# Summing a gate's products by accumulated transposes and a selector matmul

**Profiler page.** One profiled execution on the slowest core, in us unless ns is written; L12 is line 12 of the kernel. 1 busy time (PEld: TensorE's weight loads), 2 busy tenths in 40 slices (PEclk: granted clock), 3 DMA queues, 4 the chain that ended last, 5 costly groups with the idle time before them and its releaser, 6 DMA issues.

```text
span 858.4 us, 13598 instructions
## 1 busy us (share of the span) xinstructions
PE 785.3 (91%) x4955; PEld 696.7 (81%) x4955; DVE 599.8 (70%) x867; ACT 425.0 (50%) x492; POOL 538.1 (63%) x301
## 2 busy tenths in 40 slices
PE   5599999789999999997899999997889989999887
PEld 3258999768888889997788888896778889788777
DVE  7894153859999963128499999734876667788563
ACT  4001343368888855432678888543354324364421
POOL 2501485479999987873699999975443608437900
PEclk9699999999999999999899999998999999999998
DMA  7300354242212214552412211244300534302300
GB/s 308 110 0 2 111 184 148 74 110 60 53 37 64 84 37 151 192 185 90 121 37 52 59 37 37 111 151 163 111 1 1 185 117 172 122 2 74 111 19 37
DMA packets 19634, 79.79 MB, mean 93 GB/s; under 512 B 3585, under 2 KB 4481, under 8 KB 19329
## 3 DMA queue, kind: packets, MB, share of 16 engines
q1 hardware_dynamic: 18448, 73.47, 26.2%
q10 hardware_dynamic: 1136, 5.64, 1.8%
HBM read 65.72 MB, written 0.79 MB: 77 GB/s over the span
## 4 chain that ended last, share of the span: by engine, by line
PE 69%; DVE 20%; issue 3%; POOL 3%; ACT 3%; DMA 1%; SPq 0%; DVEq 0%; ACTq 0%; POOLq 0%
PE ps L491 19%; PE ps L248 11%; PE ps L250 11%; PE ps L249 11%; PE ps L482 10%; DVE ohD L1084 2%; PE ps L344 2%; DVE ru L1394 2%; PE ps L391 2%; DVE upd L1154 1%; PE ps L462 1%; POOL fold L980 1%; DVE msg L1151 1%; DVE stat L1053 1%; DVE tmp L1272 1%
## 5 line engine op out<-in xcount | busy, mean ns | idle before, releaser
L962 POOL TENSOR_TENSOR wL<-wraw,wH 128x1536 fp32r<-128x1536 f32 x71 | 250.6, 3534 | 176.8 <-ACT wH L728 176.6
L980 POOL TENSOR_TENSOR fold<-prod 128x512 f32<-128x512 f32 x192 | 244.0, 1274 | 19.5 <-DVE prod L1205 6.5
L1205 DVE TENSOR_TENSOR prod<-ps,qT 128x1024 f32<-128x1024 f32 x192 | 225.8, 1216 | 9.8 <-ACT ps L796 5.3
L796 ACT ACTIVATE ps<-ps,bcol 128x1024 f32<-128x1024 f32 x192 | 208.6, 1088 | 46.4 <-PE ps L482 46.0
L491 PE MATMUL ps<-fold,eye 128*128 128x256 f32 x768 | 197.5, 381 | 0.4
L491 PEld LDWEIGHTS ps<-fold,eye 128*128 128x128 f32 x768 | 145.3, 190 | 29.8 <-POOL fold L980 2.1
L482 PE MATMUL ps<-sel,lhs 128*128 128x512 f32 x384 | 156.3, 490 | 6.7 <-DVE prod L1205 4.6
L728 ACT CAST wH<-wraw 128x1536 fp32r<-128x1536 f32 x71 | 104.8, 1478 | 38.9 <-PE ps L250 38.7
L248 PE MATMUL ps<-wH,hTH 128*128 128x256 f32 x384 | 110.0, 286 | 3.6 <-DVE hTL L1068 2.8
L249 PE MATMUL ps<-wL,hTH 128*128 128x256 f32 x384 | 109.6, 285 | 0.0
L250 PE MATMUL ps<-wH,hTL 128*128 128x256 f32 x384 | 109.5, 285 | 0.0
(11 more groups left out here) (211 smaller groups left out, 1529.3 us busy)
## 6 DMA issues: line engine op xcount, KB each, us to landing
wraw<-in_weights SPq DMA_DIRECT2D x71, 768.0 KB, 4.3
lhs<-qgH SPq DMA_DIRECT2D x32, 96.0 KB, 2.9
lhs<-qgL SPq DMA_DIRECT2D x32, 96.0 KB, 2.5
lhs<-hgH SPq DMA_DIRECT2D x14, 192.0 KB, 2.7
lhs<-hgL SPq DMA_DIRECT2D x14, 192.0 KB, 3.2
arow<-in_att ACTq DMA_DIRECT2D x3, 768.0 KB, 4.0
arow<-in_att ACTq DMA_DIRECT2D x1, 2048.0 KB, 7.2
qT<-in_qT SPq DMA_DIRECT2D x1, 1536.0 KB, 8.5
```

The source lines that it names most:

```text
L796: act.activation(z, z, ACT.Sigmoid, bias=bcol[:, 12 + ft:13 + ft]).then_inc(S("sig_ready"), 1)
L962: pool.tensor_tensor(wL[:, i % SPL, :], wraw[:, i % RAW, :], f(wH[:, i % SPL, :]), ALU.subtract)\
L980: pool.tensor_tensor(fold[:, s, :], prod[:, s, 0:CH // 2], prod[:, s, CH // 2:CH], ALU.add)\
L1205: dve.tensor_tensor(prod[:, k % PR, :].rearrange("p (l n) -> p l n", n=NB), banks(2 * (k % ZR), 2).rearrange("p (l n) -> p l n", n=NB), q. ...
```

**Timings so far.**

- time, median of three runs: 860.62 us
- time of the profiled execution: 860.19 us
- its span: 858.4 us
- first and last reduction of the gates: 186.0 us, 554.6 us
- busy in the span: PE, DVE, ACT, POOL: 91%, 70%, 50%, 63%
- the same in the 80 us from 220 us, within the first gate: 80.00, 78.39, 65.48, 76.55 us
- granted TensorE clock in that stretch, share of full speed: 1.00

**Task.**

```python
hg = jnp.einsum('bnf,gf->bng', h3, Wg[:, :F])          # h3: 8 graphs x 32 nodes x 768
qg = jnp.einsum('blf,gf->blg', q, Wg[:, F:]) + bg      # q:  8 graphs x 64 tokens x 768
attn = jax.nn.sigmoid(hg[:, :, None, :] + qg[:, None, :, :])
qi = jnp.einsum('bnlf,blf->bnf', attn, q)              # sum over the 64 tokens
alpha = jax.nn.sigmoid(... h3 ... qi ... + bq)
hn = alpha * jnp.tanh(qi) + (1.0 - alpha) * h3
```

**Patch.** A folded chunk is now summed by four fp32 transposes of 128x128 that accumulate in PSUM (the data is the stationary operand, the identity the moving one), so that a feature tile ends as a square with four tokens times 32 nodes on partitions. After four chunks ScalarE copies two such squares to `accT` in SBUF, TensorE multiplies each by a 128x32 selector, which sums the four tokens and turns it back, and VectorE copies the 64 columns to `th`. Chunk 11 of each 12 is not folded: TensorE takes it from `prod` with eight transposes, and VectorE waits for that reduction before it writes that `prod` buffer again.

```diff
+UNF = CPB - 1
+NF = CPB - 1
...
-                def reduce(c, k):
+                def reduce(c, gb, k):
...
-                    pe.wait_ge(S("fold_ready"), c + 1)
-                    for s in range(2):
-                        m = pe.matmul(ps[:, 6 + k // GC % 2, ft % 2 * 256:ft % 2 * 256 + 256], identity,
-                                      fold[:, k % PR, s * 256:(s + 1) * 256],
-                                      start=half == 0 and s == 0, stop=half == 1 and s == 1)
+                    if kb == UNF:
+                        pe.wait_ge(S("mul_ready"), c + 1)
+                        src = prod[:, k % PR, :]
+                    else:
+                        pe.wait_ge(S("fold_ready"), gb * NF + (kb + 1))
+                        src = fold[:, k % PR, :]
+                    n = src.shape[-1] // P
+                    for s in range(n):
+                        m = pe.matmul(ps[:, 6 + k // GC % 2, ft % 2 * P:(ft % 2 + 1) * P],
+                                      src[:, s * P:(s + 1) * P], identity, start=half == 0 and s == 0,
+                                      stop=half == 1 and s == n - 1, is_transpose=True)
                     m.then_inc(S("red_done"), 1)
+                def gather(grp, par):
+                    pe.wait_ge(S("acc_copied"), grp + 1)
+                    for v in range(2):
+                        m = pe.matmul(ps[:, 6 + par, 256 + v * NB:256 + (v + 1) * NB], accT[:, par, v * P:(v + 1) * P],
+                                      bcol[:, 48:48 + NB], start=v == 0, stop=True, skip_group_check=True)
+                    m.then_inc(S("qi_mm"), 1)
...
+                        j = k // GC - 2
+                        if k % GC == 0 and (j >= 0 or not first_pair):
+                            gather(b0 * 3 + j, j % 2)
...
+                def copy_sums(red, par):
+                    act.wait_ge(S("red_done"), red)
+                    act.copy(accT[:, par, :], ps[:, 6 + par, 0:256]).then_inc(S("acc_copied"), 1)
...
-                for k in range(CPB):
+                for k in range(NF):
                     folds(base + k, k, k >= PR)
...
                     if wait:
-                        dve.wait_ge(S("fold_ready"), c - PR + 1)
+                        kb = (k - PR) % CPB
+                        if kb == UNF:
+                            dve.wait_ge(S("red_done"), c - PR + 1)
+                        else:
+                            gb = b + (g * B - (k % CPB < PR))
+                            dve.wait_ge(S("fold_ready"), gb * NF + (kb + 1))
...
-                    dve.wait_ge(S("red_done"), red)
-                    dve.tensor_reduce(th[:, 2 * q:2 * q + 2, bass.ds(b * NB, NB)], ps[:, 6 + par, :]
-                                      .rearrange("p (f l n) -> p f n l", l=8, n=NB), AX.X, ALU.add)\
-                       .then_inc(S("qi_ready"), 1)
+                    dve.wait_ge(S("qi_mm"), grp + 1)
+                    dve.tensor_copy(th[:, 2 * q:2 * q + 2, bass.ds(b * NB, NB)], ps[:, 6 + par, 256:256 + 2 * NB]
+                                    .rearrange("p (f n) -> p f n", n=NB)).then_inc(S("qi_ready"), 1)
...
-                        grp = (k - 7) // GC
-                        if k % GC == GC - 1 and (grp >= 0 or not first_pair):
+                        j = (k - 9) // GC
+                        if k % GC == 1 and (j >= 0 or not first_pair):
```

More of the change, by code:

```diff
@@ L94, in build @@
         mask = alloc(ctx, "mask", [P, 2, NT, N])
-        bcol = alloc(ctx, "bcol", [P, 48])
+        bcol = alloc(ctx, "bcol", [P, 48 + NB])
         dinv = alloc(ctx, "dinv", [P, NT])
@@ L150, in build @@
         th = alloc(gate, "th", [P, KT, N])
+        accT = alloc(gate, "accT", [P, 2, 256])
         gate.close()
@@ L206, in build @@
                 eyeR_ready zsel_step zsel_ready zero_step ones_ready colsum_mm cntT_mm mask_ready deg_ready sdeg cn_ready qT_ready qg_hi qg_lo
-                rel_hi rel_lo root_mm root_sum root_h h2_ready hg_hi hg_lo sel_ready lhs_q lhs_c0 lhs_c1 lhs_c2 lhs_in lhs_in1 z_ready sig_ready mul_ready fold_ready red_done
+                rel_hi rel_lo root_mm root_sum root_h h2_ready hg_hi hg_lo sel_ready lhs_q lhs_c0 lhs_c1 lhs_c2 lhs_in lhs_in1 z_ready sig_ready mul_ready fold_ready red_done acc_copied qi_mm
                 qi_ready qi_hi qi_lo blend_ready row_copied arg_ready th_ready alpha_ready hn_ready hn_hi hn_lo hnT x_res x_ready arow1_in arow2_in brow_in xb_ready
@@ L474, in _ @@
                 pe.wait_ge(S("sel_ready"), 1)
+                pe.wait_ge(S("ld_bcol"), 16)
                 def args(c, k, ring):
@@ L484, in args @@
                     m.then_inc(S("z_ready"), 1)
-                def reduce(c, k):
-                    ft, half = (k % CPB) // 2, k % 2
-                    pe.wait_ge(S("fold_ready"), c + 1)
-                    for s in range(2):
-                        m = pe.matmul(ps[:, 6 + k // GC % 2, ft % 2 * 256:ft % 2 * 256 + 256], identity,
-                                      fold[:, k % PR, s * 256:(s + 1) * 256],
-                                      start=half == 0 and s == 0, stop=half == 1 and s == 1)
-                    m.then_inc(S("red_done"), 1)
+                def reduce(c, gb, k):
+                    kb = k % CPB
+                    ft, half = kb // 2, k % 2
+                    if kb == UNF:
[9 more added lines that the diff above has]
+                                      stop=half == 1 and s == n - 1, is_transpose=True)
+                    m.then_inc(S("red_done"), 1)
+                def gather(grp, par):
[4 more added lines that the diff above has]
+                    m.then_inc(S("qi_mm"), 1)
                 def pair(c0, b0, pairs, first_pair, last_pair):
@@ L510, in pair @@
                                 pe.wait_ge(S("qi_ready"), b0 * 3 + (r // GC - 1))
-                            reduce(c0 + r, r % (2 * CPB))
+                            reduce(c0 + r, b0 + r // CPB, r % (2 * CPB))
                 def lhs_count(i):
@@ L527, in _ @@
                 pair(base + 6 * CPB, g * B + 6, 4 * g + 3, False, True)
+                gather(g * B * 3 + 22, 0)
                 for r in range(2 * CPB - LAGR, 2 * CPB):
-                    reduce(base + 6 * CPB + r, r)
+                    reduce(base + 6 * CPB + r, g * B + 7, r)
+                gather(g * B * 3 + 23, 1)
                 for half, b_pair in enumerate(((h2H, h2L), (qiH, qiL))):
@@ L788, in _, with sigmoids @@
                 base = g * B * CPB
-                with act.Fori(0, B) as b:
-                    for k in range(CPB):
-                        c = b * CPB + (base + k)
-                        ft = k // 2
+                def copy_sums(red, par):
+                    act.wait_ge(S("red_done"), red)
+                    act.copy(accT[:, par, :], ps[:, 6 + par, 0:256]).then_inc(S("acc_copied"), 1)
+                def sigmoids(c0, first_pair):
+                    for k in range(2 * CPB):
+                        c, ft = c0 + k, k % CPB // 2
                         act.wait_ge(S("z_ready"), c + 1)
@@ L796, in _ @@
                         act.activation(z, z, ACT.Sigmoid, bias=bcol[:, 12 + ft:13 + ft]).then_inc(S("sig_ready"), 1)
+                        j = k // GC - 2
+                        if k % GC == 0 and (j >= 0 or not first_pair):
+                            copy_sums(c0 + GC * (j + 1), j % 2)
+                sigmoids(base, True)
+                with act.Fori(1, B // 2) as bp:
+                    sigmoids(bp * (2 * CPB) + base, False)
+                copy_sums(base + 8 * CPB - GC, 0)
+                copy_sums(base + 8 * CPB, 1)
                 act.wait_ge(S("qi_ready"), 3 * B * (g + 1))
@@ L1207, in mul, with sums @@
                                       q.unsqueeze(2).broadcast_to([P, 32, NB]), ALU.mult).then_inc(S("mul_ready"), 1)
-                def sums(b, q, red, par):
-                    dve.wait_ge(S("red_done"), red)
-                    dve.tensor_reduce(th[:, 2 * q:2 * q + 2, bass.ds(b * NB, NB)], ps[:, 6 + par, :]
-                                      .rearrange("p (f l n) -> p f n l", l=8, n=NB), AX.X, ALU.add)\
-                       .then_inc(S("qi_ready"), 1)
+                def sums(b, q, grp, par):
+                    dve.wait_ge(S("qi_mm"), grp + 1)
+                    dve.tensor_copy(th[:, 2 * q:2 * q + 2, bass.ds(b * NB, NB)], ps[:, 6 + par, 256:256 + 2 * NB]
+                                    .rearrange("p (f n) -> p f n", n=NB)).then_inc(S("qi_ready"), 1)
                 def graph_pair(c0, b0, first_pair):
@@ L1218, in graph_pair @@
                         mul(c0 + k, k, b0 + k // CPB, not (first_pair and k < PR))
-                        grp = (k - 7) // GC
-                        if k % GC == GC - 1 and (grp >= 0 or not first_pair):
-                            sums(b0 + grp // 3, grp % 3, c0 + GC * (grp + 1), grp % 2)
+                        j = (k - 9) // GC
+                        if k % GC == 1 and (j >= 0 or not first_pair):
```

(7 more changed lines are left out.)

**Forecast.** VectorE was to take the lead from TensorE in the gates, at 15.8 us a graph with its wait. Saving 2 us over 14 graphs and 1.8 us at two gate ends, about 3.6 us in all, gave 857 us, range 849 to 867.

**Effect.** The edit cost 0.75% of the run time.

The changed kernel took 865.91 us (median of five runs, 865.48 to 869.17), the kernel before 860.62 us. The ratio is 1.0075, with a 95% interval of 1.0053 to 1.0096: slower, where 857 us was forecast. The profiled execution took 869.17 us, with a span of 867.3 us.

The account below looks back on a forecast made before the run.

Parts of the forecast that it names:

- the transposes would gain 1.8 us: Gates, per graph: four transposes take 0.47 us in place of 0.86, VectorE leads at about 14.1 us, 1.8 us gained.
- The stall: Once a graph VectorE stands still until TensorE has reduced the unfolded chunk: 1.7 us after the copy done meanwhile.
- its four terms: VectorE's wait once a graph: 0.46 us arguments, 0.95 us eight transposes, 0.3 us ends and signals, 0.2 us TensorE late.
- the price of the copies: On VectorE in the gates, the 680 ns sum becomes a 64-column copy of an estimated 0.15 us, three a graph.
- 1.12 to 1.15 us for a product: VectorE's cost of each of a graph's 12 products, reckoned from the profile before.
- The strongest way to the other side: VectorE's products cost 1.20 us, the stall 2 us: 16.8 us a graph, about 870 us; chance of slower 0.26.
- its two savings: 0.15 us less a graph, 2 us at 14 places, and 1.8 us at two gate ends; about 3.6 us in all.
- the 0.9 us forecast: At each gate's end the last fold and sum go, transposes, copy and selector come: about 0.9 us less.

**Why the prediction was wrong.**

The prediction had the mechanism and got the sign wrong by the size of two terms, the copies above all. It took a graph, of 12 chunks and so 12 products on VectorE, and said that VectorE would pace it and that the transposes would gain 1.8 us. Most of that would go back, because chunk 11 is not folded: once a graph VectorE must wait until TensorE has reduced it, ahead of product 14, the third of the next graph. That made 15.8 us a graph against about 15.9 us. Measured were 16.82 us against 15.96 us.

**The main cause.** The stall at the unfolded chunk costs more than the transposes gain. VectorE waited for those transposes 14 times, 22.9 us in all. With a fourth product buffer, which takes that wait away, the kernel took 843.8 us and not 865.9 us. With all chunks folded, the transposes alone, it took 847.9 us, 12 us less than the kernel before, so that the unfolded chunk, as it was put in, costs 18 us; with the unfolded chunk alone and the old sums it took 896.2 us, 37 us more than the kernel before. The two halves of the change pull against each other, and the second wins.

**The stall, as predicted but for a little.** From the end of one product to the start of the next the prediction had 1.85 us, with the copy of the sums in it (its four terms, 0.46, 0.95, 0.3 and 0.2 us, add up to 1.91 us). Measured were 2.03 us (248.58 to 250.61 us). When the product ended, TensorE was still busy for 0.48 us with the reduction of the chunk before, which came behind the selector matmul (the prediction had 0.2 us for coming late). Then came 0.46 us of arguments, 0.89 us of transposes, and 0.2 us of signals, for which it had estimated 0.3 us. TensorE's program order makes the stall: when it reduced the unfolded chunk two steps sooner and the copies came one product later, the kernel took 844.0 us with no buffer more.

**The step that failed: the price of the copies.** The prediction gave each copy of 64 columns 0.15 us, an estimate for which the kernel before had no row. Two copies a graph cost 0.47 us each, from the end of a product to the start of the next: 0.16 to 0.18 us of waiting for the selector matmul, 0.22 us of copy, and the rest before the next product starts. That wait was not foreseen. The selector matmul stands behind arguments that one product releases, the copy stands behind the next product, 1.13 us later, and arguments, selector matmul and signals took 1.3 us. Where VectorE does not wait, its instructions overlap at their ends by 0.08 us or so, and this is what the prediction's 1.12 to 1.15 us for a product and 0.15 us for a copy stood on. An instruction that waits gives up that overlap on both sides: four products took 4.62 us to their end, where 4 x 1.14 us is 4.56 us. In sum a graph is 3 x 4.62 + 2 x 0.47 + 2.03 = 16.83 us; the prediction's terms give 15.8 us, and the missing 1.0 us is the copies (0.6 us), the lost overlap (0.2 us) and the stall (0.2 us).

The copies are not the whole of it. Put one product later, a copy cost 0.13 us from its start to the next product, about as forecast, and a graph still took 16.28 us and the kernel 865.3 us: the stall then had no copy in it and was as long as before, 1.98 us from product to product.

**The strongest way to the other side** was named with two parts, products of 1.20 us whose ends nothing hides and a stall of 2 us, and put at 16.8 us a graph and 870 us. The stall was 2.03 us and the graph 16.82 us, but the rest of that agreement is luck: within a group products followed each other every 1.13 us, and what made up for it was the wait at the copies.

**The sum over the gates.** The prediction counted 14 graphs, and its two savings, 2 and 1.8 us, make 3.8 us rather than the 3.6 us that it took. In the first gate the changed kernel started product 14 at 200.61 us, the kernel before at 200.35 us: until then the gain nearly paid for the first stall. Six graphs then cost 4.7 us (100.5 against 95.9 us), and the ten products after them took 0.6 us less than before. The ends of the gates brought the 0.9 us forecast (from the start of the last product to the first cast of the result 4.5 us, before 5.4 us). So the first gate is 3.5 us longer and the second 3.2 us.

**What stays open.** The executions of the changed kernel scatter from 864.8 to 869.2 us, and in both profiles, taken at 869.2 and 868.4 us, the granted clock is lower for some microseconds in the attention after the gates (0.83 and 0.91 from 640 to 660 us, before 1.00). Work in that part took 2.0 and 0.7 us longer than before, which is the most that the clock can account for there. The execution profiled before had such stretches elsewhere. What brings them there was not tried.

**What to carry to other kernels.**

Before work is taken from one engine by letting another read a ring of buffers directly, look who frees the buffer, and at which place in the reader's program order it does: a release behind work that waits for the next product stops the producer for the whole of both. Where an instruction is put so that it waits a little for its data each time, count its whole length and the lost overlap on both sides, not its share in a full pipeline; with the copy one step later, where it did not wait, four products and a copy took 4.66 us at best and not 5.08 us. A change of two parts is worth splitting: here one half was a gain of 12 us, the other a loss, and with a buffer and a later copy both were a gain (839.4 us, and with two chunks unfolded 834.1 us).

**What the runs showed of the hardware.**

- fp32 transposes of 128x128, accumulating in one PSUM region, follow each other every 0.11 to 0.12 us (eight in 0.89 us), and each loads its own stationary operand (records of 140 ns, which overlap the transposes before).
- GpSimd's folds of 1.27 us by their records followed each other every 1.24 us when nothing held them up (copies every 4.96 us for four folds), so a record's length was an upper bound for the pace here too.
- A wait of 0.16 us ahead of a short copy on VectorE cost 0.42 us: four products and a copy took 5.08 us with it and 4.66 us without.
